# Feed-forward layer-norm statistics: one full-precision product, or two rounded ones

**Profile.** How to read it: one execution, slowest core, us unless ns; L and a number is a source line. 1 busy time by engine, 2 the same in 40 slices (tenths; PEclk the granted TensorE clock), 3 DMA queues, 4 the chain that set the end, 5 groups by cost and what they waited for, 6 DMA issues and landing times.

```text
span 1691.2 us, 24956 instructions
## 1 busy us (share of the span) xinstructions
PE 1557.5 (92%) x8954; PEld 1491.0 (88%) x8954; DVE 1179.9 (70%) x1729; ACT 490.6 (29%) x735; POOL 251.2 (15%) x171
## 2 busy tenths in 40 slices
PE   3766768999999999899699999999999999999996
PEld 3555557999999999899599999999999999999996
DVE  5899896877787786799789997454444555544453
ACT  2534523234333333455343343111111111001100
POOL 4432431122222221000231220100000000000000
PEclk9967869999999999899799999999999999999998
DMA  7545211000000000110000101211000015553227
GB/s 176 132 105 133 84 40 47 1 1 0 0 0 0 0 15 11 44 32 0 1 20 20 39 19 44 76 40 34 25 25 25 25 63 63 68 51 57 101 19 58
DMA packets 110790, 71.59 MB, mean 42 GB/s; under 512 B 74212, under 2 KB 102806, under 8 KB 110486
## 3 DMA queue, kind: packets, MB, share of 16 engines
q1 hardware_dynamic: 105943, 70.87, 19.1%
q10 hardware_dynamic: 4800, 0.09, 0.2%
HBM read 56.70 MB, written 16.19 MB: 43 GB/s over the span
## 4 chain that ended last, share of the span: by engine, by line
PE 78%; DVE 10%; issue 6%; ACT 2%; POOL 2%; DMA 1%; ACTq 0%; SPq 0%; DVEq 0%; POOLq 0%
PE bank L1644 43%; PE bank L1280 9%; PE bank L1292 9%; PE bank L1462 7%; PE bank L1735 4%; DVE S L344 1%; PE bank L276 1%; PE bank L830 1%; DVE SQ L336 1%; DVE HL L1354 1%; PE bank L1999 1%; PE bank L1680 1%; DVE amax L611 1%; DVE pool L1100 1%; DVE gate L1135 1%
## 5 line engine op out<-in xcount | busy, mean ns | idle before, releaser
L1644 PE MATMUL bank<-xhi,kwh 128*128 (+1 forms) x1024 | 349.9, 342 | 0.3 <-DVEq L2099 0.3
L1644 PE MATMUL bank<-xlo,kwh 128*128 (+1 forms) x1024 | 349.3, 341 | 0.0
L1644 PE MATMUL bank<-xhi,kwl 128*128 (+1 forms) x1024 | 349.0, 341 | 0.0
L2042 DVE TENSOR_TENSOR prod<-sgk,bank 128x392 f32<-128x392 f32 x128 | 71.9, 562 | 271.5 <-ACT sgk L2025 271.5
L2025 ACT ACTIVATE sgk<-bank 128x392 f32<-128x392 f32 x128 | 63.7, 498 | 530.7 <-PE bank L1999 274.5
L1644 PEld LDWEIGHTS bank<-xhi,kwh 128*128 128x128 f32 x1024 | 192.6, 188 | 0.7 <-issue 0.7
L1644 PEld LDWEIGHTS bank<-xlo,kwh 128*128 128x128 f32 x1024 | 192.4, 188 | 0.0
L1644 PEld LDWEIGHTS bank<-xhi,kwl 128*128 128x128 f32 x1024 | 192.2, 188 | 0.0
L1292 PE MATMUL bank<-HH,wq 128*128 128x392 f32 x512 | 183.5, 358 | 0.6 <-DVE HL L1354 0.6
L1292 PE MATMUL bank<-HL,wq 128*128 128x392 f32 x512 | 173.4, 339 | 0.0
L1280 PE MATMUL bank<-XH,wq 128*128 128x392 f32 x512 | 171.5, 343 | 1.6 <-DVE XH L1084 0.9
(11 more groups left out here) (218 smaller groups left out, 3097.4 us busy)
## 6 DMA issues: line engine op xcount, KB each, us to landing
cwraw<-in_L_conv_conv_w SPq DMA_DIRECT2D x16, 576.0 KB, 3.9
kraw<-in_L_ffn_w_gate SPq DMA_DIRECT2D x16, 512.0 KB, 3.7
kraw<-in_L_ffn_w_up SPq DMA_DIRECT2D x16, 512.0 KB, 4.9
y_d<-XC SPq DMA_DIRECT2D x8, 784.0 KB, 3.9
fin<-y_d SPq DMA_DIRECT2D x8, 784.0 KB, 9.6
out<-fin SPq DMA_DIRECT2D x32, 196.0 KB, 8.1
X<-in_x SPq DMA_DIRECT2D x12, 392.0 KB, 5.9
raw<-in_L_ffn_up_kernel SPq DMA_DIRECT2D x8, 512.0 KB, 5.4
```

What stands on the lines that cost most here:

```text
L1644: mm = nc.tensor.matmul(dst, w(t), v(t), start=t == 0 and k == 0, stop=t == n - 1 and k == 2)
L2042: nc.vector.tensor_tensor(prod[:, f, :], sgk[:, f, :], banks[2 + f][:, 0:TC], ALU.mult).then_inc(k_prod, 1)
```

**Old kernel.**

| | us |
|---|---|
| time, median of 3 runs | 1692.74 |
| the profiled execution's own time | 1693.21 |
| its span | 1691.2 |
| TensorE busy, over the span | 1557.5 (92%) |
| VectorE busy, over the span | 1179.9 (70%) |
| chunk from 429 to 478 us: TensorE busy | 48.44 |
| the same chunk: VectorE busy | 38.00 |
| the same chunk: ScalarE busy | 18.49 |
| the same chunk: GpSimd busy | 12.29 |
| one ScalarE table load | 1.28 |
| one ScalarE pass over 128x392 | 0.59 |

**Reference program.**

```python
def _ln_c(v, eps=1e-06):
    m = jnp.mean(v, axis=1, keepdims=True)
    s = jnp.var(v, axis=1, keepdims=True)
    return (v - m) / jnp.sqrt(s + eps)
...
    t = _to_tokens(x)
    t = t + _L0_ffn_ref(_ln_t(t), L0_ffn_up_kernel, L0_ffn_up_bias, L0_ffn_down_kernel, L0_ffn_down_bias)
    x = _from_tokens(t, x)
    x = x + _L1_conv_ref(_ln_c(x), L1_conv_conv_w, L1_conv_conv_b, L1_conv_prelu_a)
```

**Change tried.** In the feed-forward stage alone, the total over channel tiles is rounded by ScalarE to float32r (SQR, tile 1), VectorE subtracts the rounded total from the total (tile 2), and TensorE sums both parts with a rounded column of 1/512 that is read with stride 0 as a matrix. SQR lies on the same bytes as SQ. The back variance moves from block 6 to 7, the ahead variance from 12 to 13, and with them root, reciprocal and product. A mean waits for the root that read the bank before it, and no longer for the store of the normalised chunk.

```diff
@@ -98,6 +98,7 @@
 
     ident = small("ident", [P, P], F32)
     mean_w = small("mean_w", [P, P], F32)
+    mean_c = small("mean_c", [P, 1], F32R)
     ident_b = small("ident_b", [P, P], BF16)
     up_bias = small("up_bias", [P, FT], F32)
     dn_bias = small("dn_bias", [P, CT], F32)
@@ -130,6 +131,7 @@
     o += 4096
     D = at("D", o, [P, CT, TC], F32)
     SQ = at("SQ", o + 6272, [P, CT, TC], F32)
+    SQR = at("SQR", o + 6272, [P, CT, TC], F32R)
     sraw = at("sraw", o, [P, NSW // 2, SF], F32)
     o += 12544
     oW = o
@@ -326,6 +328,23 @@
     def ln_var_wide(pe, n):
         pe.wait_ge(sq_totalled, n + 1)
         nc.tensor.matmul(banks[0][:, 0:TC], mean_w[:], SQ[:, 0, :], start=True, stop=True).then_inc(var_ready, 1)
+
+
+
+    total_hi, total_lo, mean_rounded = sem("total_hi"), sem("total_lo"), sem("mean_rounded")
+
+    def round_total(act, done, n, e):
+        act.wait_ge(done, n + 1)
+        nc.scalar.activation(SQR[:, 1, :], SQ[:, 0, :], ACT.Copy).then_inc(total_hi, 1)
+
+    def rest_of_total(dve, e):
+        dve.wait_ge(total_hi, e + 1)
+        nc.vector.tensor_tensor(SQR[:, 2, :], SQ[:, 0, :], SQR[:, 1, :].bitcast(F32), ALU.subtract).then_inc(total_lo, 1)
+
+    def mean_of_parts(pe, e):
+        pe.wait_ge(total_lo, e + 1)
+        nc.tensor.matmul(banks[0][:, 0:TC], view(mean_c, 0, [0, P]), SQR[:, 1, :], start=True, stop=False)
+        return nc.tensor.matmul(banks[0][:, 0:TC], view(mean_c, 0, [0, P]), SQR[:, 2, :], start=False, stop=True)
 
     def ln_std_wide(act, n, e):
         act.wait_ge(var_ready, n + 2)
@@ -1296,12 +1315,17 @@
         def chunk(c, back, ahead):
             for f in range(FT):
                 up(c, f)
-                for on, n, at_f in ((back, n_c, 3), (ahead, nb, 9)):
-                    n = n(c - 1 if on is back and n is n_c else c + 1) if on else None
-                    if on and f == at_f:
-                        ln_mean(pe, n)
-                    if on and f == at_f + 3:
-                        ln_var_wide(pe, n)
+                if back and f == 3:
+
+                    pe.wait_ge(std_ready, n_c(c - 1))
+                    mean_of_parts(pe, c * 4 - 2).then_inc(mean_ready, 1)
+                if back and f == 7:
+                    mean_of_parts(pe, c * 4 - 1).then_inc(var_ready, 1)
+                if ahead and f == 9:
+                    pe.wait_ge(std_ready, nb(c + 1))
+                    mean_of_parts(pe, c * 4).then_inc(mean_ready, 1)
+                if ahead and f == 13:
+                    mean_of_parts(pe, c * 4 + 1).then_inc(var_ready, 1)
                 if f >= 2:
                     down(c, f - 2)
             down(c, FT - 2)
@@ -1309,6 +1333,7 @@
 
         pe.wait_ge(weights_kept, NQ * QP + RING)
         pe.wait_ge(plane_relu, NQ * 2 + 2)
+        pe.wait_ge(mean_rounded, 1)
         chunk(0, False, True)
         with pe.Fori(0, NCH - 2) as i:
             chunk(i + 1, True, True)
@@ -1325,13 +1350,21 @@
                 act.wait_ge(hidden_ready, c * FT + hbuf_free(f))
                 nc.scalar.activation(HF[:, hbuf(f), :], banks[1 + hbuf(f)][:, 0:TC], ACT.Gelu_apprx_tanh,
                                      bias=up_bias[:, f:f + 1]).then_inc(gelu_done, 1)
+                if back and f == 2:
+                    round_total(act, totalled, n_c(c - 1), c * 4 - 2)
                 if back and f == 4:
                     ln_square(act, n_c(c - 1))
                 if back and f == 6:
+                    round_total(act, sq_totalled, n_c(c - 1), c * 4 - 1)
+                if back and f == 7:
                     ln_std_wide(act, n_c(c - 1), 1)
+                if ahead and f == 8:
+                    round_total(act, totalled, nb(c + 1), c * 4)
                 if ahead and f == 10:
                     ln_square(act, nb(c + 1))
                 if ahead and f == 12:
+                    round_total(act, sq_totalled, nb(c + 1), c * 4 + 1)
+                if ahead and f == 13:
                     ln_std_wide(act, nb(c + 1), 0)
 
         chunk(0, False, True)
@@ -1341,6 +1374,8 @@
 
     def ffn_vector(dve):
         dve.sem_inc(hidden_ready, HB)
+        dve.wait_ge(const_ready, CONSTS)
+        nc.vector.tensor_copy(mean_c[:], mean_w[:, 0:1]).then_inc(mean_rounded, 1)
 
         def chunk(c, back, ahead):
             for f in range(FT):
@@ -1366,18 +1401,26 @@
                     late_gate(dve, f)
                 if not back and f == FT - 1:
                     mixing_vector(dve)
+                if back and f == 2:
+                    rest_of_total(dve, c * 4 - 2)
                 if back and f == 3:
                     ln_centre(dve, n_c(c - 1), xchunk(c - 1))
                 if back and f == 6:
+                    rest_of_total(dve, c * 4 - 1)
+                if back and f == 7:
                     ln_rstd_wide(dve, n_c(c - 1))
-                if back and f == 7:
+                if ahead and f == 8:
+                    rest_of_total(dve, c * 4)
+                if back and f == 8:
                     dve.wait_ge(wc_stored, 16 * NQ + 16)
                     ln_apply_columns(dve, n_c(c - 1), c - 1)
                 if ahead and f == 9:
                     ln_centre(dve, nb(c + 1), xchunk(c + 1))
                 if ahead and f == 12:
+                    rest_of_total(dve, c * 4 + 1)
+                if ahead and f == 13:
                     ln_rstd_wide(dve, nb(c + 1))
-                if ahead and f == 13:
+                if ahead and f == 14:
                     ln_apply_wide(dve, nb(c + 1), D[:])
             if ahead:
                 dve.wait_ge(normed, normed_by(nb(c + 1)))
```

**After the run.** Change in run time: +0.95%.

| | before | after |
|---|---|---|
| time, median | 1694.85 (4 runs, 1691.97 to 1697.51) | 1708.40 (4 runs, 1707.14 to 1710.27) |
| ratio | | 1.0095, 95% interval 1.0083 to 1.0108 |
| profiled execution's own time, its span | 1693.21, 1691.2 | 1707.14, 1704.2 |
| a middle chunk (update to update) | 49.05 | 50.82 |

A forecast was written before the change was run, and what follows sets the result against it. TensorE was taken to bound the middle feed-forward chunks, busy 48.4 of 49.0 us. Growth of 1.2 to 2.7 us a chunk, by six, shaded down to plus 7 us, gave 1700 us, range 1687 to 1709.

The forecast's parts named there:

- two rounded products: Feed-forward statistics: two rounded products cost 0.36 us against 0.65 us for one full-precision product; 28 statistics give back 8.4 us.
- The wait for the store: Before the mean in six chunks: waiting for the normalised chunk's column-ordered store, 0.8 us with refill, was to go.
- The handover: In front of each product: passing through ScalarE (0.59 us) and VectorE (0.57 us), with chunk waits of 3.2 to 4.7 us.
- the first mean: In a middle chunk: TensorE waits 1 us for VectorE's rest, behind its second and third splits.
- the second variance: In a middle chunk, one block later than before: a wait of 0.7 us was forecast.
- the chunk's border: Next input's low split on VectorE, with 0.4 us to spare before, was to end 0.5 to 1 us late.
- the two end chunks: First and last feed-forward chunks: growth was put at near nothing.
- The way to the other side: Rests arrive before TensorE asks; 8.4 us of products and 5 us of wait gained: 1679 us; faster had chance 0.20.

**Why the direction was right and the size was not.**

The main cause of the slowdown is one wait: TensorE works in program order and stands still at the two means of a middle chunk (1.13 us and 1.94 us of lost starts) until VectorE, behind its own list, has made the rest of the total, that is, what the rounding left over. With the rests still made but not waited for, the kernel took 1694.5 us where the change took 1708.4 us, and a middle chunk 48.5 us where it took 50.8 us. With no handover at all (GpSimd writes the rounded total, and the rest is left out) it took 1690.7 us, with ScalarE's rounding but no rest 1692.15 us; the kernels before that ran beside these took 1695.2 us.

The steps of the prediction:

- *TensorE bounds the chunk, and two rounded products cost 0.36 us where the full one costs 0.65 us.* Right. Where the parts were ready, the pair started 0.18 us apart. The Trainium skill (FP8 and Floating Point Precision, TensorE Precision Notes) says that a true float32 product takes four passes; 0.65 us against 0.18 us, 3.7 times, agrees nearly with that. What a saved 0.3 us is worth is another question: with the rounded products alone, at the old places and without a rest, the kernel took 1696.9 us against 1695.2 us. Of the 1.2 us saved in a middle chunk 0.25 us stayed, as GpSimd's add then met VectorE's split and the mean waited longer; a wait for the rounded column (1.6 us) and a lower clock behind the first chunk (1.6 us) took more than that back.
- *The wait for the store, 0.8 us in six chunks, goes.* Right: full products at the new places, with means that wait for the root, took 48.4 us a chunk, 0.6 us less than before.
- *The handover brings waits of 3.2 to 4.7 us into a chunk, and the chunk grows by 1.2 to 2.7 us.* Right in the sum: 3.9 us of lost starts, and 1.77 us of growth. Single by single: 1.13 us before the first mean (1 us was said), 1.94 us before the second (1 to 2). The last two were smaller than said: 0.43 us at the second variance (0.7), 0.2 us at the chunk's border (0.5 to 1).
- *By six, shaded down because the waits partly absorb each other, and near nothing for the two end chunks: plus 7 us.* This step failed. The middle of the range just worked out, 1.95 us, times six is 11.7 us, and even its low end gives 7.2 us; nothing in the rows supported cutting it to 7. The waits had already been followed one behind the other in the chunk, so what they absorb was in the sum. Six middle chunks grew by 12.6 us: six times 1.77 us, 0.4 us more in the first, and 1.6 us in one where TensorE's clock fell, for which the sum had no term. The first chunk, put near nothing, grew by 2.3 us: TensorE waits at its start for the rounded column, which VectorE makes behind the last gates, and from VectorE's low split to the first product 5.6 us passed and not 4.0. The measured change is 13.5 us.

The way to the other side, in which the rests arrive before TensorE asks, would have needed VectorE to come to the rest in time. In one middle chunk of the kernel after, TensorE was ready for the second mean at 457.15 us and ScalarE had rounded the total at 456.1 us, but VectorE began the rest at 458.5 us. Nor was a gain of 13.4 us to be had: with no handover at all a middle chunk took 47.6 us and not 49.05 us, but the kernel gained only 4.5 us, since the column's wait and a lower clock behind the first chunk took 1.6 us each.

**What to carry to other kernels.**

A cheaper instruction on the engine that bounds a stage is worth its saving only if its operands arrive by the same way; one more hop through an engine that works a long list in order costs the place in that list, not the half microsecond of the operation. Make the small operand where it comes into being (here the last add writes the rounded total; whether the rest can be made as cheaply was not tried), or put the consumer later than the producer's place in its list, block by block: the variance of the finished chunk, moved one block later, found its parts ready. Putting the rest ahead of the next block's two splits was not tried. In the chunk shown it could have started 0.8 us earlier, at 457.66 us where the reciprocal makes way, an estimate from VectorE's rows, and still behind TensorE's being ready at 457.15 us. And when waits have been followed one after another through a whole period, multiply by the number of periods and do not discount them a second time.

**What the runs showed of the hardware.**

Behind a wait of TensorE its clock fell in some chunks and not in others. The kernel after loses 1.94 us before the second mean in every middle chunk, at a granted clock of 1.00; once, behind the wait that ended at 611.58, the clock fell. Windows of the kernel after (duration, busy time of the engines, clock, DMA):

```profile
609.00:612.00 3.00, 1.22 (x7) 0.89 (x6) 2.97 (x5) 0.59 (x1) 0.00 (x0) 1.00 0.00 0
612.00:615.00 3.00, 3.00 (x12) 3.00 (x11) 2.96 (x3) 0.00 (x0) 0.00 (x0) 0.51 0.00 0
615.00:618.00 3.00, 3.00 (x17) 3.00 (x16) 2.80 (x4) 1.35 (x2) 0.00 (x0) 0.93 0.00 0
```

A clock of 0.51 is the lower of the two levels, 1.2 GHz. Products then started 0.33 us apart and not 0.18, and that chunk took 52.4 us, 1.6 us more than the others. The change with its rounded column made at the kernel's start lost the same 1.6 us in the chunk before that one. The four kernels whose rounded products wait for no rest (no handover, ScalarE's rounding alone, the rests made but not waited for, the products alone at the old places) lost 1.4 to 1.6 us behind the first chunk, at a clock of 0.83 or 0.90 from 330 to 340 us. Neither the kernel before nor the one with full products at the new places shows a granted clock under 1.00 between 330 and 668 us. The length of the waits does not tell the cases apart: with the products alone at the old places the clock fell behind waits of 0.87 and 0.84 us at the first chunk's end, and the kernel before has waits of 0.87 and 0.85 us there without a fall. What decides in which chunk it happens was not found.

The other surprise is how little decides who waits for whom. In the kernel before, GpSimd's add began 0.22 us behind VectorE's rounding split, which took 0.36 us. With the rounded products alone at the old places, 0.3 us shorter each, the add began 0.08 us ahead of that split, which then took 2.02 us.
